# An audio tower's first stage: unread fp32 products placed in TensorE's waits

## What was changed

Unread products of the whole array (fp32, the identity as weights, columns of a loaded constant as the moving side) are put into TensorE's program of the first stage: 128 columns after the transposed probabilities, 256 after the projection, 512 before the first probabilities and after the scores of chunk 1, 128 in place of the scores in steps 5 and 6, and 256 at the start of step 6. They write banks 4 or 1 of PSUM. The helper moves up unchanged.

```diff
@@ -1537,6 +1537,11 @@
             pe.wait_ge(s["consts_loaded"], 16 * 7)
             pe.sem_inc(s["p_used"], 2)
 
+            def whole_array(bank, n):
+
+
+                M(ps[:, bank, 0:n], ident[:, :], vec_sb[:, 0:2, :].rearrange("p a d -> p (a d)")[:, 0:n], start=True, stop=True)
+
             def segment_scores(i, u):
 
                 loads = 16 * (i // 2 + 1) if isinstance(i, int) else 8 * (i + 2 - u)
@@ -1551,16 +1556,21 @@
             def segment_step(i, u, att, proj, ahead):
                 c = i - 1
                 if att:
+                    if not proj:
+                        whole_array(4, CW)
                     pe.wait_ge(s["probs_ready"], i + 1)
                     for t in range(CT):
                         ins = T(ps[:, 1, t * P:(t + 1) * P], p_seg[:, t, :])
                     ins.then_inc(s["probsT_ps"], 1)
+                    whole_array(4, P)
                     pe.wait_ge(s["probsT_ready"], i + 1)
                     for t in range(CT):
                         ins = M(psf[:, 1024 + t * D:1024 + (t + 1) * D], pT_seg[:, t, :],
                                 h[:, bass.ds(i * CT + t, 1), :].rearrange("p a d -> p (a d)"), start=True, stop=True)
                     ins.then_inc(s["attn_ready"], 1)
                 if proj:
+                    if not att:
+                        whole_array(4, 2 * P)
                     pe.wait_ge(s["ln_ready"], c + 1)
                     for k in range(KD):
                         for t in range(CT):
@@ -1568,6 +1578,10 @@
                     ins.then_inc(s["lnT_ps"], 1)
                 if ahead:
                     segment_scores(i + 1, 1 - u)
+                    if not proj:
+                        whole_array(4, CW)
+                elif proj:
+                    whole_array(1, P)
                 if proj:
                     pe.wait_ge(s["lnT_ready"], c + 1)
                     pe.wait_ge(s["packsT_ready"], c + 1)
@@ -1644,11 +1659,6 @@
                     ins.then_inc(s["p_used"], 1)
 
             pe.wait_ge(s["qst_ready"], 1)
-            def whole_array(bank, n):
-
-
-                M(ps[:, bank, 0:n], ident[:, :], vec_sb[:, 0:2, :].rearrange("p a d -> p (a d)")[:, 0:n], start=True, stop=True)
-
             for n in range(3 * MAXG):
                 for_maxima(0, n)
                 if n >= 3 * MAXG // 2:
```

## The program it belongs to

```python
x = x.reshape(B, -1, SEGMENT_SIZE, D)[:, :, ::DILATION_RATE, :]
scores = jnp.einsum('bsqd,bskd->bsqk', x, x) * (1.0 / sqrt(D))
h = jnp.einsum('bsqk,bskd->bsqd', jax.nn.softmax(scores, axis=-1), x).reshape(B, -1, D)
...
x = _layernorm(h).reshape(b * t, c)
q, k, v = x @ Wq.T + bq, x @ Wk.T + bk, x @ Wv.T + bv
h = h + jnp.tile(softmax(q @ k.T / 16) @ v, (1, 1, 16))
```

## Where the time went without the edit

| | |
|---|---|
| time, median of 3 runs | 1697.83 us (1697.47 to 1698.88) |
| the profiled execution's own time | 1701.2 us |
| its span | 1699.4 us |
| TensorE busy, whole span | 1469.9 us (86%) |
| mean granted TensorE clock, whole span | 0.929 |
| TensorE busy, 0 to 60 us | 36.36 us |
| DVE busy, 0 to 60 us | 32.29 us |
| ScalarE busy, 0 to 60 us | 13.73 us |
| granted clock, 0 to 60 / 60 to 75 / 75 to 90 / 90 to 110 us | 0.89 / 1.00 / 0.66 / 0.50 |

### Its profile

One profiled execution on the slowest core, in us unless ns is written; L12 is line 12 of the kernel. 1 busy time (PEld: TensorE's weight loads), 2 busy tenths in 40 slices (PEclk: granted clock), 3 DMA queues, 4 the chain that ended last, 5 costly groups with the idle time before them and its releaser, 6 DMA issues.

```text
span 1699.4 us, 23727 instructions
## 1 busy us (share of the span) xinstructions
PE 1469.9 (86%) x7966; PEld 1149.8 (68%) x7966; DVE 1159.8 (68%) x2183; ACT 669.8 (39%) x968; POOL 549.8 (32%) x484
## 2 busy tenths in 40 slices
PE   5779997768686969584589999999999999999998
PEld 4654443435463636363468888888888888999997
DVE  5557774677777786865465666676776677877875
ACT  1315546232323232333211233443344346767773
POOL 0001212000101010105475234454345436666651
PEclk9869998888898989895789999999999999999999
DMA  3310001000000000000020155445445547777773
GB/s 119 130 38 1 0 1 53 1 0 1 13 1 12 0 12 1 12 1 16 29 72 20 54 153 142 126 123 147 143 100 153 143 116 204 219 221 215 220 228 120
DMA packets 53575, 142.77 MB, mean 84 GB/s; under 512 B 19410, under 2 KB 35922, under 8 KB 48068
## 3 DMA queue, kind: packets, MB, share of 16 engines
q1 hardware_dynamic: 29332, 112.48, 18.7%
q0 software_dynamic: 24192, 29.64, 9.7%
HBM read 118.47 MB, written 26.25 MB: 85 GB/s over the span
## 4 chain that ended last, share of the span: by engine, by line
PE 47%; issue 22%; DVE 13%; POOL 10%; ACT 5%; DMA 2%; DVEq 0%; SPq 0%; ACTq 0%; POOLq 0%
PE ps L1730 5%; POOL acc L679 5%; PE ps L1692 5%; PE ps L335 5%; PE ps L337 4%; PE ps L336 4%; PE ps L1643 4%; PE ps L1707 3%; POOL x_rows_g L665 3%; PE ps L1607 3%; PE ps L1593 2%; PE ps L1535 2%; PE ps L1875 1%; PE ps L1876 1%; PE ps L1921 1%
## 5 line engine op out<-in xcount | busy, mean ns | idle before, releaser
L335 PE MATMUL ps<-u_hi,w_hi 128*128 128x256 f32 (+2 forms) x968 | 337.2, 348 | 15.2 <-DVE prod_t L1456 8.2
L337 PE MATMUL ps<-u_hi,w_lo 128*128 128x256 f32 (+2 forms) x968 | 331.8, 343 | 0.0
L336 PE MATMUL ps<-u_lo,w_hi 128*128 128x256 f32 (+2 forms) x968 | 331.7, 343 | 0.0
L679 POOL DMA_INDIRECT acc<-e_rows,scatter_ids x110 | 194.9, 1771 | 297.8 <-ACT e_rows L917 194.4
L335 PEld LDWEIGHTS ps<-u_hi,w_hi 128*128 128x128 f32 x968 | 183.3, 189 | 40.4 <-DVE prod_t L1456 8.7
L1456 DVE TENSOR_TENSOR prod_t<-act_t,ps 128x512 f32<-128x512 f32 x138 | 94.7, 686 | 155.5 <-ACT act_t L895 155.1
L337 PEld LDWEIGHTS ps<-u_hi,w_lo 128*128 128x128 f32 x968 | 183.9, 190 | 23.1
L336 PEld LDWEIGHTS ps<-u_lo,w_hi 128*128 128x128 f32 x968 | 183.6, 190 | 21.3
L895 ACT ACTIVATE act_t<-ps 128x512 f32<-128x512 f32 x138 | 82.1, 595 | 270.0 <-PE ps L337 267.8
L1875 PE MATMUL ps<-w,hid_hi 128*128 128x256 f32 x552 | 154.2, 285 | 0.0
L1876 PE MATMUL ps<-w,hid_hi 128*128 128x256 f32 x552 | 153.3, 283 | 0.0
(11 more groups left out here) (289 smaller groups left out, 2891.9 us busy)
## 6 DMA issues: line engine op xcount, KB each, us to landing
raw_w<-e_w SPq DMA_DIRECT2D x39, 1416.0 KB, 6.1
raw_w<-e_w SPq DMA_DIRECT2D x39, 768.0 KB
xT<-x_cols SPq DMA_DIRECT2D x6, 512.0 KB, 5.3
h<-x_rows SPq DMA_DIRECT2D x6, 512.0 KB, 6.1
u_dram<-x SPq DMA_DIRECT2D x6, 512.0 KB, 2.6
acc<-h SPq DMA_DIRECT2D x6, 512.0 KB, 2.6
out<-acc SPq DMA_DIRECT2D x5, 512.0 KB, 7.6
x_rows_g<-u_dram,gather_ids POOLq DMA_INDIRECT x110, 3.0
```

The lines of the kernel that those rows point to most:

```text
L335: nc.tensor.matmul(outp, st_hi, mv_hi, start=start, stop=False)
L336: nc.tensor.matmul(outp, st_hi, mv_lo, start=False, stop=False)
L337: return nc.tensor.matmul(outp, st_lo, mv_hi, start=False, stop=stop)
L679: nc.gpsimd.indirect_dma_start(acc, bass.IndirectOffsetOnAxis(ap=scatter_ids[:, n:n + 1], axis=0), e_rows[:, t, :], None, compute_op=ALU.a ...
```

## A guess before measuring

A chain over DVE, ScalarE and TensorE's own pieces was taken to bound the first stage, not TensorE alone. Half-clock prices of 6.7, 3.5 and 1.5 us made 11.7; three quarters, 9 us, gave 1689 us, between 1684 and 1697.5.

## Measured

New time over old: 0.9967, so close to no change.

The changed kernel takes 1694.47 us (median of 10 runs, 1692.14 to 1697.21), the kernel before 1698.95 us (10 runs on the same chip, 1697.47 to 1702.82). The ratio is 0.9967, 95% interval 0.9958 to 0.9975: 4.5 us faster by the medians. The forecast was 1689 us, 9 us faster, between 1684 and 1697.5.

What follows compares the result with a forecast made beforehand.

Steps and rivals of the forecast that it cites:

- The main cause: First stage: TensorE's granted clock falls to 1.2 GHz in three loop stretches, each after short products and waits; unread products partly fill these.
- The price of a full low stretch: First stage's loop: a step takes 10.86 us at the full clock and 13.16 with a low stretch, 2.3 us more.
- the added products cost nothing on the path: First stage: 128 added columns cost 0.63 us at half clock, inside waits of 1.1 to 3.9 us, so no cost counted.
- the later stages pass the gain on: After the first stage: the 9 us saved there reach the kernel's end, giving 1689 us.
- the share: First stage: three quarters of 11.7 us, 9 us, is saved, as waits are partly filled and the stage boundary stays idle.
- a sum of 11.7 us: First stage and next maxima: total price of half clock, from 6.7 us, 3.5 us and 1.5 us.
- the 3.5 us of the last rows: End of first stage: projection takes 3.65 instead of 1.88 us, transposes around it about 0.9 and 0.8 us more.
- the 1.5 us of the next stage's first maxima: Next stage's start: six maxima take about 0.85 us each, unread product included, where DVE alone allows 0.6.
- the 6.7 us of the loop and step 5: First stage: two loop steps pay 2.3 us each for the low clock, and step 5 about 2.1 us.

## Review

### Why the prediction was right in direction and twice too large

- The main cause, that unread products raise TensorE's granted clock in the first stage, was right. With the same products cut to 8 columns the kernel took 0.9998 of the time before (0.9988 to 1.0008); with their 128 to 512 columns it took 0.9967 (0.9958 to 0.9975), 4.5 us less. It is the size of the products that does it, not their number or their places. The granted clock of the whole span, averaged over the runs, rose from 0.9287 to 0.9314 with the change and was 0.9289 with 8 columns. The measured gain comes from the two products that stand in every step, 128 columns behind the transposed probabilities and 256 behind the projection: kept alone they gave 0.9958 (0.9945 to 0.9972), left out alone 1.0002 (0.9992 to 1.0012).
- The price of a full low stretch, 2.3 us a step, was right: steps 2 to 4 took 10.8 to 11.0 us at the full clock and 12.7 to 13.2 us with a full low stretch.
- That the added products cost nothing on the path was right. The pieces that hold them take what they took before: 3.45 us from the projection to the transposes of the packs, 2.01 us from the transposed probabilities to the product with h.
- That the later stages pass the gain on fits the pair of traces, but is not tested finely: from the first product for the maxima to the end it is 1594.3 us before and 1594.0 us in the changed kernel (1699.4 - 105.15 and 1695.4 - 101.41), and 1591.7 us in a second trace of the unchanged kernel (1692.2 - 100.53).
- The step that failed is the share: three quarters of a sum of 11.7 us, 9 us, were expected to be saved, and 38% was (4.5 of 11.7). Two groups of terms were too large. First, the 3.5 us of the last rows (step 6, which only projects) and the 1.5 us of the next stage's first maxima were not saved at all: the clock is at half from about 84 to 114 us, the projection there still takes 3.65 us, and from step 6's transposes to the maxima it is 12.13 us, 12.12 before. With more columns in just this place (512 behind the last two projections and in place of the missing scores, 768 on either side of step 6, 128 after each of the first maxima too) the clock there rose from 0.50 to 0.94 and the kernel took 0.9941 of the time before (0.9926 to 0.9955), 4.4 us less than with the change; its trace shows 2.1 us of this in the last rows and 1.6 us in the maxima. Second, the 6.7 us of the loop and step 5 came from one trace. A second trace of the unchanged kernel had other low stretches in the loop, and its four steps took 43.8 instead of 48.1 us; the trace used for the sum was of an execution of 1701.2 us, 2.3 us above the median of ten runs. With the changed kernel too a loop step could still pay (12.74 us in its trace).
- The sum also left out the first step. The granted clock reads 1.00 from 15 to 25 us in the trace that it was read from, but the product of the probabilities with h takes 3.78 us there, in both traces of the unchanged kernel, and 1.99 us at the full clock. With more columns in every wait of the stage this product took 1.99 us, and the first step 7.88 instead of 10.83 us.
- The size of the sum is borne out only by luck. With more columns in every wait the median fell by 13.5 us (two of twelve runs were no faster than the kernel before, for a reason that is open). Against the trace that gave 11.7 us, the traced run of this kernel saved 2.95 us in the first step, which the sum leaves out, 7.6 us from step 1 to step 6's transposes (64.36 to 56.73 us), 1.4 us in the maxima, and nothing in the last rows, where it took 12.55 us instead of 12.12. No run here has the last rows at the full clock, so their 3.5 us stay an estimate.

The Trainium skill, "TensorE: Matmul & The Clock Gate", Part 1, "What's actually happening", says that the observation that sets the clock runs freely and doesn't restart with a kernel, so that the same kernel differs from run to run. The traces agree on the difference: in step 1 of the unchanged kernel the product with h took 3.78 us in one execution and 1.99 us in the other. The same page, in "Why this matters for your kernels", advises against long idle gaps between bursts of products. In these runs short waits went before a fall as well: in the unchanged kernel the clock fell near 53 us behind waits of at most 1.6 us. Breaking up the waits was not enough either: products of eight columns at the same places break them up as often, and the kernel gained nothing (0.9998).

### What to carry to other kernels

Where a chain of other engines leaves TensorE short pieces of work on the path, look at the granted clock by windows and price one low stretch by two equal steps, one at each level; that price held here. Check the granted clock by the duration of equal work: it can read 1.00 early in a trace where the products take twice their time. How many stretches there are must be taken from several executions, not from one trace, and a gain this small from many runs. In these runs small unread products gave nothing and large ones did: fill each wait as far as it goes at the full clock, begin with a place that is at half clock in every execution, and check by that place's own duration that it came back.

### What the runs showed of the hardware

- An unchanged program had its half-clock stretches at other places in another execution, and its first stage differed by 5.0 us of 91; at its end, where TensorE has only short products and waits, both executions fell to half before about 88 us and stayed there until after 110 us.
- Products of 8 columns with a full load of 128 x 128 weights gave nothing (ratio 0.9998, mean granted clock 0.9289 against 0.9287 before); 128 and 256 columns at two of these places, the ones in every step, gave 0.9958 (0.9306).
- TensorE was busy 3.65 of 5 us from 95 to 100 us, with the 48-column projection, and the granted clock was 0.50 in all of that stretch, as it had been since about 88 us.
- The granted clock of the first trace reads 1.00 until about 28 us, while its product of 3.78 us at 19.65 us has the half-clock duration (1.99 us at the full clock); a second trace of the same program reads 0.50 for the same work with the same duration.
